# A graph and mixture-of-experts kernel: the four messages of a slot in one row behind layers 1 and 2

### What does this kernel compute?

```python
# x is 6250 x 256; 100000 edges (src, dst), sorted by dst
def gnn(Xe, src, dst, W_dis):                 # Xe = layernorm(x)
    q = Xe @ W_dis.T * 0.25                   # 16 columns
    E = sum(q[src] * q[dst], -1)
    aij, rij = relu(E), relu(-E)
    A_sum, R_sum = segment_sum(aij, dst), segment_sum(rij, dst)
    XeA_sum = segment_sum(Xe[src] * aij[:, None], dst)
    return (XeA_sum + Xe * R_sum[:, None]) / (A_sum + R_sum + 0.01)[:, None]
x = x + gnn(layernorm(x), src, dst, W_dis)
def ffn(x, ...):                              # 8 experts, 256 -> 256 -> 256 -> 256
    w = softmax(mean(x, 0) @ Wr + br)         # mean over one entry here
    h = relu(bn(x @ W1[e] + b1[e]))           # layer 1
    h = relu(bn(h @ W2[e] + b2[e]))           # layer 2
    return sum over e of w[:, e] * (h @ Wo[e] + bo[e])   # layer 3
x = x + ffn(layernorm(x), ...)
```

### What does the change do?

On TensorE, in every slot with a batch, the four messages follow one another behind layers 1 and 2; the first half of layer 3 stands between these two layers. A transpose and the first biases move with them. On VectorE, `one_hot_t` follows `low_1` directly; the first sum and its one-hot pair come behind the first half of `low_2`, the other three behind the second half. ScalarE's order is as it was, and so are buffers and semaphores.

```diff
@@ TensorE, one slot
                     if one:
                         layer_1(*one, 0)
                         layer_1(*one, 1)
-                    if k is not None:
-                        messages(k, 0)
-                        messages(k, 1)
-                    if g is not None and e == 5:
-                        turn(g, 1)
-                    if slot < NE * NG and e == 1:
-                        biases(slot // NE, 0)
                     if k is None and two:
                         layer_2(*two, 0)
                     if three_:
...
                         layer_2(*two, 0)
                     if two:
                         layer_2(*two, 1)
+                    if g is not None and e == 5:
+                        turn(g, 1)
+                    if slot < NE * NG and e == 1:
+                        biases(slot // NE, 0)
                     if k is not None:
-                        messages(k, 2)
-                        messages(k, 3)
+                        for s in range(SB):
+                            messages(k, s)
                         q_of_destinations(k + 2)
@@ VectorE, one slot
                         low_1(*one, 0)
                         low_1(*one, 1)
                     if k is not None:
-                        add(k, 0, block_at)
-                        one_hot(k + 1, 0)
-                        add(k, 1, block_at)
-                        one_hot(k + 1, 1)
                         one_hot_t(k + 2)
...
                     if two:
                         low_2(*two, 0)
+                    if k is not None:
+                        add(k, 0, block_at)
+                        one_hot(k + 1, 0)
+                    if two:
                         low_2(*two, 1)
                     if k is not None:
-                        add(k, 2, block_at)
-                        one_hot(k + 1, 2)
-                        add(k, 3, block_at)
-                        one_hot(k + 1, 3)
+                        for s in range(1, SB):
+                            add(k, s, block_at)
+                            one_hot(k + 1, s)
```

### Where does the old version spend its time?

One profiled execution on the slowest core, in us unless ns is written; L12 is line 12 of the kernel. 1 busy time (PEld: TensorE's weight loads), 2 busy tenths in 40 slices (PEclk: granted clock), 3 DMA queues, 4 the chain that ended last, 5 costly groups with the idle time before them and its releaser, 6 DMA issues.

```text
span 1492.2 us, 29495 instructions
## 1 busy us (share of the span) xinstructions
PE 1385.4 (93%) x8986; PEld 1303.2 (87%) x8986; DVE 1170.8 (78%) x3200; ACT 1087.7 (73%) x2221; POOL 878.0 (59%) x917
## 2 busy tenths in 40 slices
PE   4843679999999999999999999999999999999998
PEld 4842468899999999999999999999999999999997
DVE  6552777788888888898888898888888898766664
ACT  5622467777777877787777877887777878777776
POOL 1007777777777777777777777777777774000000
PEclk9656689999999999999999999999999999999999
DMA  7645786777677677677767777777677775444444
GB/s 238 206 152 171 221 250 213 239 216 226 209 220 241 209 243 232 216 235 220 223 211 229 226 220 234 226 223 234 215 219 221 233 225 178 123 150 125 132 133 132
DMA packets 172850, 308.34 MB, mean 207 GB/s; under 512 B 40890, under 2 KB 73462, under 8 KB 172694
## 3 DMA queue, kind: packets, MB, share of 16 engines
q1 hardware_dynamic: 128774, 176.99, 36.8%
q0 software_dynamic: 43920, 129.43, 29.0%
HBM read 285.68 MB, written 20.64 MB: 205 GB/s over the span
## 4 chain that ended last, share of the span: by engine, by line
PE 80%; DVE 4%; issue 3%; POOL 3%; ACT 2%; DMA 1%; DVEq 0%; ACTq 0%; POOLq 0%
PE bank L836 23%; PE bank L841 11%; PE bank L842 11%; PE bank L843 11%; PE bank L885 6%; PE bank L886 6%; PE bank L887 6%; POOL rows L810 3%; PE bank L826 1%; PE bank L905 1%; PE bank L898 1%; ACT h_f L1004 1%; DVE acc L1145 1%; DMA rows<-xn_table,step 1%; DVE xg L1182 0%
## 5 line engine op out<-in xcount | busy, mean ns | idle before, releaser
L810 POOL DMA_INDIRECT rows<-xn_table,step x880 | 868.2, 987 | 268.3 <-issue 259.4
L1004 ACT ACTIVATE h_f<-bank,bn_c,bn_s 128x384 f32<-128x384 f32 (+1 forms) x544 | 355.9, 654 | 193.2 <-PE bank L843 191.0
L987 ACT ACTIVATE rows<-rows 128x256 f32<-128x256 f32 x880 | 377.2, 497 | 95.1 <-DVE rows L1124 93.9
L836 PE MATMUL bank<-rows,hot 128*128 128x258 f32 x1760 | 436.5, 393 | 9.6 <-issue 9.5
L836 PEld LDWEIGHTS bank<-rows,hot 128*128 128x128 f32 x1760 | 340.0, 196 | 53.0 <-issue 11.3
L885 PE MATMUL bank<-wh,h_hi 128*128 128x256 f32 x784 | 244.8, 312 | 3.5 <-issue 3.5
L1227 DVE TENSOR_TENSOR h_lo<-h_f,h_hi 128x384 fp32r<-128x384 f32 (+1 forms) x272 | 145.2, 543 | 124.7 <-ACT h_hi L1019 122.8
L886 PE MATMUL bank<-wh,h_lo 128*128 128x256 f32 x784 | 220.2, 281 | 0.0
L887 PE MATMUL bank<-wl,h_hi 128*128 128x256 f32 x784 | 219.0, 279 | 0.0
L1145 DVE TENSOR_TENSOR acc<-acc,bank 128x258 f32 x440 | 183.2, 416 | 7.5 <-PE bank L836 6.2
L1130 DVE TENSOR_TENSOR hot<-iota,step 128x256 f32<-128x256 f32 x440 | 184.0, 419 | 0.0
(11 more groups left out here) (174 smaller groups left out, 1892.8 us busy)
## 6 DMA issues: line engine op xcount, KB each, us to landing
wl<-wl_rows SPq DMA_DIRECT2D x408, 256.0 KB, 3.9
hot_t<-dst_rows SPq DMA_DIRECT2D x110, 256.0 KB
rows<-xn_table,step POOLq DMA_INDIRECT x880
xn_table<-xnq POOLq DMA_DIRECT2D x6, 1088.0 KB, 5.9
xnq<-in_x SPq DMA_DIRECT2D x6, 1024.0 KB, 7.4
xt_f<-xn_table SPq DMA_DIRECT2D x15, 384.0 KB
xg<-in_x SPq DMA_DIRECT2D x15, 384.0 KB
out<-acc SPq DMA_DIRECT2D x15, 384.0 KB
```

The lines of the kernel that those rows point to most:

```text
L810: pool.indirect_dma_start(out=rows[:, r, s, :], out_offset=None, in_=table_ap, in_offset=bass.IndirectOffsetOnAxis(ap=step[:, r, s:s + 1], ...
L836: mm = M(prod[s % 2][:, 0:MW], hot[:, s, h, :], rows[:, k % RING, s * H + h, 0:MW], start=(h == 0), stop=(h == H - 1))
L987: A(rows[:, r, s, 0:D], rows[:, r, s, 0:D], ACT.Copy, scale=rows[:, r, s, D:D + 1]).then_inc(msg_ready, 1)
L1004: A(h_f[:, m, 0:T], zed[m][:, 0:T], ACT.Relu, bias=bn_c[:, layer, 2 * e + m:2 * e + m + 1], scale=bn_s[:, layer, 2 * e + m:2 * e + m + 1]) ...
```

### What were the times without the change?

| what | value |
|---|---|
| median of 3 runs | 1494.38 us |
| profiled execution, own time | 1493.84 us |
| its span in the profile | 1492.2 us |
| mean granted TensorE clock | 0.954 |
| TensorE (PE) busy | 1385.4 us, 93% |
| VectorE (DVE) busy | 1170.8 us, 78% |
| ScalarE (ACT) busy | 1087.7 us, 73% |
| GpSimd (POOL) busy | 878.0 us, 59% |
| chain that ended last | PE 80%, DVE 4%, issue 3%, POOL 3%, ACT 2% |

### Did it help?

The kernel now needs 9.4% more time.

The kernel after takes 1633.48 us (median of 4 runs, 1633.09 to 1638.42), the kernel before 1493.89 us in the runs beside it. The ratio is 1.0942, 95% interval 1.0923 to 1.0961: 139.6 us slower.

The account below looks back on a forecast made before the run. The prediction took TensorE to bound the kernel, with no idle time to win. It added 104 slots x 1.2 us = 125 us to the 1494 us before and forecast 1615 us, range 1560 to 1655.

Parts of the forecast that it names:

- TensorE bounds the kernel and cannot win: TensorE, busy for all 200.00 us from 800 to 1000 us, has no idle time to win; the change can only open waits.
- The rival: ScalarE and VectorE reach sums 0 and 1 before messages 1 and 2 end; time stays at 1494 us; chance within 0.2%: 0.04.
- The chain that makes sums 0 and 1 late: Sums stand behind layer 2's low halves on VectorE, these behind ScalarE; message 2 starts 0.7 us late, message 3 some 0.3 us.
- 1.2 us in every slot: Late messages 2 and 3 cost 1.0 us, with restarts 1.2 us a slot; over 104 slots 125 us.
- restarts: Addition for TensorE's restarts after the waits in a slot, raising the loss from 1.0 us to 1.2 us.
- Slots with statistics or the split of x wait longer: Slots in which VectorE also does residual statistics or splits x wait longer than the others; no size given.

### Why was the prediction right, and what it missed?

**The main cause.** After the change the kernel takes 139.6 us longer (1633.48 against 1493.89 us), because the messages' two banks are not emptied in time. Message 2 needs sum 0 and message 3 needs sum 1. With the four messages in one row VectorE has little more than the time of messages 0 and 1 for them, and on VectorE they stand behind the low halves of layer 2, which wait for ScalarE's relus and casts, which in turn stand behind ScalarE's scalings of other messages. TensorE's idle time ahead of messages grew from 9.6 to 80.9 us in the profile, and the idle time ahead of their weight loads from 53.0 to 193.4 us. Taking links out of this chain, with the row kept, gave the time back step by step: with the scalings behind layer 2's relus the kernel took 1579.39 us; with the transpose and the square root out of the way too, 1550.75 us; with sum 1 ahead of the second low half as well, 1530.86 us. At that point the row's 16 matmuls took 3.68 us without a gap and the ordinary slot 10.13 us against 10.08 before. So the row itself costs next to nothing in an ordinary slot, once the queues of ScalarE and VectorE are ordered to suit it.

**TensorE bounds the kernel and cannot win.** The prediction said that TensorE had no idle time in the slots, so that a new order could only open waits. That held. The instruction counts are the same, and from 800 to 1000 us its busy time fell from 200.00 to 188.22 us. The rival, that ScalarE and VectorE would reach sums 0 and 1 in time and nothing be lost, did not come true: in the ordinary slot message 2 started 0.48 us late.

**The chain that makes sums 0 and 1 late.** The prediction counted from the start of layer 1 and had the row begin at 5.25 us, layer 2's relu at 5.4, the first cast end at 6.7 and sum 0 end at 7.6. Measured in an ordinary slot: 5.26, 5.21, 6.46 and 7.39 us. It read the slot before as 10.2 us long, where its rows give 10.08 us (716.08 to 726.16); nothing in its sum hangs on that. The Trainium skill, "PSUM — Partial Sum Buffer", section "Engine vs sequencer instructions", states that the queues of ScalarE and VectorE are strict first-in, first-out; the trace agrees, for no sum passed the low half ahead of it.

**1.2 us in every slot.** The prediction charged this for the late messages 2 and 3. It was too large for six of the eight slots of a group: they grew by 0.63 to 0.93 us. Sum 0 came 0.2 us sooner than forecast, and message 2 started 0.48 us late instead of 0.7. Message 3 was late again by 0.3 us, as forecast: its first weight load started 1.16 us behind message 2, which takes 0.87 us. The row as a whole took 0.88 us more, so of the 0.2 us put on top for restarts the rows leave 0.1 us.

**Slots with statistics or the split of x wait longer.** The prediction named these slots without giving them a price, and put the reason on VectorE. The slot with the statistics did grow by 2.46 us, but not for that reason. VectorE's statistics fitted into its wait for ScalarE, and sum 0 ended 1.92 us into the row, no later than the 2.13 us of the first slots. Sum 1 was late, because ScalarE's table load for the square root stands between layer 2's two relus: message 3 waited 1.53 us for it. Putting the square root behind both relus gave back 0.96 us of that slot, and only then did the statistics show (11.10 us against 10.41 us in the ordinary slot). The slot with the split of x grew by 0.92 us like the ordinary ones: its VectorE work, too, fitted into the wait for ScalarE, and came to the surface only when ScalarE was made faster (11.2 against 10.4 us of its neighbours).

**What was missed.** Besides ScalarE's table load, one move was missed. The transpose of x moved behind layer 2 along with the messages, while ScalarE's copy of it stayed ahead of layer 2's relus. The prediction did not look at this move. It made the sixth slot 2.33 us longer instead of about 0.9, and in three of these slots the granted clock then fell to 1.2 GHz, which cost another 14 us. With the transpose alone put back the kernel took 1603.21 us, 30 us less, and the clock between 800 and 1000 us was 1.00. That the forecast of 1615 us is only 18 us low is in part luck. The term of 1.2 us in each of 104 slots gave 125 us where some 0.84 us a slot, 88 us, was measured; against these 37 us too much stand some 54 us left out: about 21 us for the table load (1.6 us in each of 13 slots), 19 us for the transpose (1.5 us in each of 13) and 14 us for the clock. The sum of the prediction, 1494 + 125 us, is besides 1619 us and not 1615.

**Both halves of the change cost, each by itself.** With VectorE's order alone changed the kernel took 1707.80 us: message 2 waited 1.36 us for a sum behind the low half. With TensorE's order alone changed it took 1646.14 us, against an expectation of 1510: the sums were in time and the row ran without a gap, but VectorE stood idle ahead of the sums for 217.0 us in all, and everything behind them in its queue came late, so that TensorE waited for VectorE ahead of layer 3 (78.6 us) and ahead of the products of the destinations, which started only 0.52 us behind the end of the VectorE instruction they need (`one_hot_t`). VectorE is busy for 175.44 of 200 us in the kernel before; it has too little slack to wait for messages that come late in the slot. The two orders have to fit each other, and the old pair did: messages in two pairs, each with over 3 us of other TensorE work behind it in which VectorE clears the banks.

### What carries over to other kernels?

Where products go through a pair of banks, producers put in one row leave the consumer only the length of the row for its work; ask for every wait in the row what stands ahead of the consumer in its own queue, and follow that over all engines. When a block of instructions moves on one engine, look for everything that moves along with it, and for the instruction on another engine that waits for it ahead of something critical. An engine that is 88% busy can be nearly as rigid as one at 100%: here an order that made VectorE wait for some 2 us in a slot made the slots 1.5 us longer on average.

### What did the runs show of the hardware?

- The clock can fall on a kernel whose TensorE is 94% busy. In after the granted clock had stayed at 2.4 GHz from 300 to 800 us and then fell to 1.2 GHz for some 10 us in each of three sixth slots, behind a pause of 1.76 us in the row. The sixth slots of the other nine full groups behind the first had a pause of 1.76 to 1.82 us and kept the clock. With the pause shortened to 0.38 us by moving the transpose back, it did not fall in a sixth slot of these groups; it fell once near 600 us, for some 3 us, behind a pause of 1.56 us in a fourth slot.
- The square root's table load is 1.28 us long in the rows of after. From the end of the cast ahead of it (694.20 + 0.51) to the start of the square root (696.02) it took 1.31 us, and the next relu needed no load of its own:

```profile
694.20 0.51 ACT L1016 CAST h_hi<-h_f 128x384 fp32r<-128x384 f32 x1
694.73 1.28 ACT L1020 ACT_TABLE_LOAD   x1
696.02 0.20 ACT L1020 ACTIVATE sd<-var 128x3 f32<-128x3 f32 x1
696.13 0.66 ACT L1001 ACTIVATE h_f<-bank,bn_c,bn_s 128x384 f32<-128x384 f32 x1
```

The Trainium skill, "ScalarE: Activation LUTs", section "What ACT_TABLE_LOAD costs", gives 1283 ns for the load, which this row bears out, and a drain of about 1380 ns on top of it, which these rows do not show.
